# A DLRM tower on one core: interaction products cut into quarters, with other TensorE work between them, and the first block reordered

## The chip, the cores and the metric

One core of one Trainium2 chip runs the whole program. The metric is the device time of one execution in microseconds. Three runs of the kernel before gave 423.54, 425.04 and 426.76; the median is 425.04.

## The reference

For each of 2048 samples, 26 rows of 128 numbers are looked up in 26 tables and put beside a dense row of 128. All pairwise dot products of the 27 rows, with the dense row, go through a tower of three matrix products:

```python
e = stack([tbl_f[ids[:, f]] for f in range(26)])            # (2048, 26, 128)
combined = concatenate([dense[:, None, :], e], axis=1)      # 27 rows a sample
inter = einsum('bfd,bgd->bfg', combined, combined)
z = concatenate([dense, inter[:, iu, ju]], axis=1)          # upper triangle: 351 products
h = concatenate([z, dense], axis=1)                         # 607
h = maximum(h @ W_top1 + b_top1, 0)                         # 512
h = maximum(h @ W_top2 + b_top2, 0)                         # 256
y = h @ W_top3                                              # (2048, 1)
```

Everything is fp32.

## The kernel before

The batch is worked in 8 blocks of 256 samples, each of two tiles of 128. `X` holds the 27 rows of a block's samples with the 128 dimensions on the partitions. It is filled in two ways.

- **Selections.** Nine small tables (`KEPT`, 8 or 10 chunks of 125 rows) stay in SBUF, split into a high and a low part. For each of them DVE compares the ids with the row numbers (`masks`, L470: a `onehot` chunk of 125 x 256, in a ring of 20 chunks), TensorE multiplies the high and the low part of each chunk by it (`select`, L576 and L577: 16 or 20 matmuls), and ACT copies the sum into `X` (`select_out`, L346). Selection `j` of block `n` needs its masks (`s_hot`); the masks need free ring slots (`s_used`). `ids_to_psum` (L558) spreads the ids of two tables over the partitions.
- **Gathers.** POOL fetches the other 17 rows of a tile by indirect DMA (L306) into one of three slots of `rows`; with the dense row they are five groups, which TensorE transposes (`transposes`, L593) into PSUM and ACT (groups 0, 2, 4; L314) or DVE (groups 1, 3; L433) copies to `X`.

When `X` is there, `gram` (L606) makes the 27 x 27 products of each sample, in four units of 64 samples; the trace holds 128 matmul records of a 32-column stationary operand and 26 moving columns for each unit, and as many weight loads. DVE folds the results with 26 transposes into `pairs` (`fold`, L504), TensorE transposes those (`pair_transposes`, L615), ACT and DVE split them (`pairs_T_out`, `pairs_T_rest`), and `layer1`, `layer2` (L621, each product as three matmuls of high and low parts) and `layer3` (L654) follow one block later, between the selections of the next block. Layer 1 needs the weights split too (`split_weights` on ACT and on DVE), which is done once, in block 0.

The order of each engine's queue is written out by hand. On TensorE block `n` runs: selections 2 and 3, pair transposes, then four times a selection and a quarter of layer 1, the transposes of tile `2n` between selection 8, layer 2 and layer 3, selection 0 of the next block, `gram` 0 and 1 with the transposes of tile `2n+1`, selection 1 of the next block, `gram` 2 and 3. Block 0 has nine selections, then the five groups of tile 0, then selection 0 of block 1 and the same end. On DVE block 0 is: masks, two group copies, `split_weights`, masks for block 1.

Of the kernel before, what the change touches and what calls it, by code (L numbers as in the profile page):

```python
# [4 lines left out]
P = 128  # L5
# [4 lines left out]
TILE = 128  # L10
# [22 lines left out]
GROUPS_ACT, GROUPS_DVE = [0, 2, 4], [1, 3]  # L33
# [28 lines left out]
TR_BANKS = [[7, 4, 7, 4, 7], [6, 7, 6, 7, 6]]  # L62
# [3 lines left out]
M3_BANK = 5  # L66
# [13 lines left out]
def dlrm_kernel(nc, dense, ids, ids_kept, tables, w1, b1, w2, b2, w3, identity, pick, out):  # L80
# [10 lines left out]
    with ctx:  # L91
# [32 lines left out]
        pairs_T_lo = sb("pairs_T_lo", [P, NK, BLOCK], f32r)  # L124
        dense_T_hi = sb("dense_T_hi", [P, BLOCK], f32r)
        dense_T_lo = sb("dense_T_lo", [P, BLOCK], f32r)
        h1_hi = sb("h1_hi", [P, M1, BLOCK], f32r)
        h1_lo = sb("h1_lo", [P, M1, BLOCK], f32r)
# [28 lines left out]
        assert early + 8 * HID1 + 4 * NK * HID1 + 4 * M1 * HID2 <= late  # L157
# [59 lines left out]
        def moved(t, g):  # L217

            mine, s = (GROUPS_ACT, s_tr_act) if g in GROUPS_ACT else (GROUPS_DVE, s_tr_dve)
            return s, t * len(mine) + mine.index(g) + 1  # L220
# [91 lines left out]
        def _(act):  # L312
# [35 lines left out]
            def groups_out(t, *groups):  # L348
                for g in groups:
                    act.wait_ge(s_tr, tile_groups(t, g))  # L350
                    group_out(copy, t, g).then_inc(s_tr_act, 1)

            def dense_T_out(n):

                act.wait_ge(s_tr_act, (2 * n + 2) * len(GROUPS_ACT))
# [39 lines left out]
            for n in range(BLOCKS):  # L395
                if n == 0:
# [6 lines left out]
                    groups_out(0, 0, 2, 4)  # L403
                    split_weights()
                else:
                    for j in range(4):
                        select_out(n, j)
# [3 lines left out]
                    for m in range(M1):  # L411
                        select_out(n, 4 + m)
                        h1_out(n - 1, m, M1_BANKS[m])
                    groups_out(2 * n, 0)
                    select_out(n, 8)
                    for m in range(M2):
                        h2_out(n - 1, m)
                    groups_out(2 * n, 2)
                    y_out(n - 1)
                    groups_out(2 * n, 4)  # L420
                groups_out(2 * n + 1, 0, 2, 4)
                dense_T_out(n)
# [8 lines left out]
        def _(dve):  # L431
# [49 lines left out]
            def groups_out(t, *groups):  # L481
                if t % 2 == 0 and t:
                    dve.wait_ge(s_gram, UNITS * (t // 2))
# [35 lines left out]
            for n in range(BLOCKS):  # L519
# [4 lines left out]
                else:  # L524
                    for i in range(COLS):
                        fold(n - 1, i)
                    masks(n, 4, AHEAD)
                    pairs_T_rest(n - 1)
                    masks(n, 5)
                    for m in range(M1):  # L530
                        masks(n, 6 + m)
                        h1_rest(n - 1, m, M1_BANKS[m])
# [18 lines left out]
        def _(pe):  # L551
# [10 lines left out]
            def select(n, j):  # L562
                i, f = n * NS + j, KEPT[j]
                pe.wait_ge(s_hot, i + 1)
                if i % 2 and (i + 1) // 2 + 1 < NS * BLOCKS // 2:

                    ids_to_psum((i + 1) // 2 + 1)
                if n == 0:
                    pe.wait_ge(s_lo, j + 1)
                if i >= 3:  # L570
                    pe.wait_ge(s_sel_out, i - 2 if j == 2 else i - 1)
                for c in range(CHUNKS[f]):
                    hot = onehot[0:ROWS_P, chunk_number(i, c) % RING, :]
                    dst = selected(j)
                    last_c = c == CHUNKS[f] - 1
                    nc.tensor.matmul(dst, table_hi[0:ROWS_P, AT[f] + c, :], hot, start=c == 0, stop=False)  # L576
                    done = nc.tensor.matmul(dst, table_lo[0:ROWS_P, AT[f] + c, :], hot, start=False, stop=last_c)  # L577
                    done.then_inc(s_used, 1)

            def transposes(t, g0, g1):  # L580
                if t % 2 == 0 and g0 == 0 and t:

                    pe.wait_ge(s_h1_lo, M1 * (t // 2 - 1) + 1)
                for g in range(g0, g1):
                    if g == 0:
                        pe.wait_ge(s_dense[t % SLOTS], 16 * (t // SLOTS + 1))
                    count = sum(1 for col in GROUPS[g] if col)
                    pe.wait_ge(s_rows[t % SLOTS][g], 16 * count * (t // SLOTS + 1))
                    before = [h for h in range(g) if TR_BANKS[t % 2][h] == TR_BANKS[t % 2][g]]
                    if before:  # L590
                        pe.wait_ge(*moved(t, before[-1]))
                    for j, col in enumerate(GROUPS[g]):
                        last = nc.tensor.transpose(ps[:, TR_BANKS[t % 2][g], j * TILE:(j + 1) * TILE],  # L593
                                                   rows[:, t % SLOTS, GATHERED.index(col), :], ident[:, :])
                    last.then_inc(s_tr, 1)

            def wait_in_X(t):
                pe.wait_ge(*moved(t, GROUPS_ACT[-1]))
                pe.wait_ge(*moved(t, GROUPS_DVE[-1]))

            def gram(n, u):
                for j in range(UNIT):
# [6 lines left out]
                last.then_inc(s_gram, 1)  # L609
# [32 lines left out]
            def layer2(n, m):  # L642
                if m == 0:
                    pe.wait_ge(s_h1_lo, M1 * (n + 1))
                cols = slice(m * P, (m + 1) * P)
                for k in range(M1):
                    last = products(ps[:, M2_BANKS[m], 0:BLOCK], w2_hi[:, k, cols], w2_lo[:, k, cols],
                                    h1_hi[:, k], h1_lo[:, k], k == 0, k == M1 - 1)
                last.then_inc(s_m2, 1)
# [48 lines left out]
            def ahead(n, j):  # L698
                if n + 1 < BLOCKS:
                    select(n + 1, j)  # L700

# [3 lines left out]
            for n in range(BLOCKS):  # L705
                if n == 0:
                    for j in range(NS):
                        select(n, j)
                    pe.wait_ge(s_ident, 16)
                    transposes(0, 0, NG)  # L710
                    pe.wait_ge(s_pad, 1)
                else:
                    for j in (2, 3):
                        select(n, j)
                    pair_transposes(n - 1)
                    for m in range(M1):
                        select(n, 4 + m)
                        layer1(n - 1, m)
                    transposes(2 * n, 0, 1)
                    select(n, 8)  # L720
                    layer2(n - 1, 0)
                    transposes(2 * n, 1, 2)
                    layer2(n - 1, 1)
                    transposes(2 * n, 2, 4)
                    layer3(n - 1)
                    transposes(2 * n, 4, 5)
                ahead(n, 0)
                transposes(2 * n + 1, 0, 1)
                pe.wait_ge(s_sel_out, NS * (n + 1))
                wait_in_X(2 * n)  # L730
                gram(n, 0)
                transposes(2 * n + 1, 1, 3)
                if n >= 1:
                    pe.wait_ge(s_y, n)
                gram(n, 1)
                transposes(2 * n + 1, 3, 5)
                ahead(n, 1)
# [50 lines left out]
```

## Time and profile before

| | |
|---|---|
| median of 3 runs | 425.04 us |
| the profiled execution | 425.44 us |
| its span, first to last instruction | 423.6 us |
| mean granted TensorE clock | 0.948 |
| TensorE busy | 358.7 us, 85% |
| DVE, ACT, POOL busy | 310.8, 147.7, 261.3 us |

The busy time of TensorE is that of its matmul records, whose ends are modelled; "idle before" is the time from the end of one record to the start of the next, with the engine that released it, or "issue" where the profile shows none. [...] A block ends, below, where its last `gram` record gives way to the next instruction: at 79.10, 126.73, 171.70, 217.30, 269.72, 317.99, 363.86 and 407.48 us.

### The profile page before, as it was taken

What the parts mean: (1) busy time and instruction counts of PE and PEld (TensorE: products, weight loads), DVE (VectorE), ACT (ScalarE), POOL (GpSimd) and SP (SyncE); (2) the same over time, 40 slices, a digit from 0 to 9 for tenths busy, and PEclk for the clock granted to TensorE, in tenths of its full rate; (3) what the DMA queues carried; (4) which work ended last, traced back from release to release, by engine and by line L of the source; (5) the groups of instructions that cost most, each with busy time, mean ns of one, the idle gap of its engine ahead of it and who ended that gap; (6) DMA issues with size and microseconds to landing.
All of it is one profiled execution on the core that took longest, in us unless ns stands there. A gap on an engine that the chain in (4) does not pass through costs nothing.

```text
span 423.6 us, 14445 instructions
## 1 busy us (share of the span) xinstructions
PE 358.7 (85%) x6328; PEld 326.3 (77%) x6328; DVE 310.8 (73%) x931; ACT 147.7 (35%) x232; POOL 261.3 (62%) x276
## 2 busy tenths in 40 slices
PE   1756638799979998899979998799979998899758
PEld 0755537699868987798869987699868987799556
DVE  3999586787589956995785956778589956894351
ACT  3551513133424243334413343133424253233502
POOL 6777777777777777777777477772677667100000
PEclk9998959699999999999977999699999999899998
DMA  8995212121222122221222122220222112000000
GB/s 170 270 265 154 58 51 65 53 58 50 72 53 58 51 62 63 53 55 52 69 58 52 43 52 61 57 52 25 60 58 53 50 46 59 17 0 2 3 4 2
DMA packets 16338, 26.85 MB, mean 63 GB/s; under 512 B 7413, under 2 KB 10181, under 8 KB 16276
## 3 DMA queue, kind: packets, MB, share of 16 engines
q0 software_dynamic: 8704, 17.84, 16.2%
q1 hardware_dynamic: 7572, 8.09, 7.7%
q8 instruction: 50, 0.82, 0.8%
q14 instruction: 12, 0.10, 0.1%
HBM read 25.91 MB, written 0.01 MB: 61 GB/s over the span
## 4 chain that ended last, share of the span: by engine, by line
PE 72%; DVE 15%; issue 9%; ACT 2%; DMA 1%; SPq 1%
PE ps L576 17%; PE ps L577 15%; PE ps L606 12%; PE ps L621 12%; DVE onehot L470 9%; PE ps L593 8%; PE ps L558 3%; DVE pairs L504 2%; PE ps L654 2%; DVE table_lo L436 2%; DVE pairs_T_lo L436 1%; PE ps L668 1%; DMA raw<-in_tbl 1%; PE ps L615 1%; SPq L250 1%
## 5 line engine op out<-in xcount | busy, mean ns | idle before, releaser
L306 POOL DMA_INDIRECT rows<-in_tbl,idx x272 | 261.1, 960 | 100.2 <-issue 79.3
L470 DVE TENSOR_SCALAR onehot<-ps 125x256 fp32r<-125x256 f32 x608 | 206.7, 414 | 0.1
L576 PE MATMUL ps<-onehot,table_hi 125*128 125x256 f32 x608 | 166.1, 307 | 10.2 <-DVE onehot L470 8.6
L577 PE MATMUL ps<-onehot,table_lo 125*128 125x256 f32 x608 | 159.2, 296 | 0.0
L576 PEld LDWEIGHTS ps<-onehot,table_hi 125*128 125x128 f32 x608 | 124.9, 205 | 16.7 <-DVE onehot L470 11.4
L577 PEld LDWEIGHTS ps<-onehot,table_lo 125*128 125x128 f32 x608 | 125.3, 206 | 1.0 <-issue 1.0
L346 ACT COPY X<-ps 128x256 f32<-128x256 f32 x72 | 47.9, 688 | 151.3 <-PE ps L577 108.9
L433 DVE COPY X<-ps 128x512 f32<-128x512 f32 x32 | 38.1, 1192 | 63.2 <-PE ps L593 63.2
L606 PE MATMUL ps<-X 128*32 128x26 f32 x4096 | 54.2, 195 | 25.6 <-issue 22.6
L606 PEld LDWEIGHTS ps<-X 128*32 128x32 f32 x4096 | 45.2, 109 | 36.0 <-issue 31.6
L314 ACT COPY X<-ps 128x384 f32<-128x384 f32 (+1 forms) x48 | 49.1, 1028 | 55.8 <-PE ps L593 54.6
L593 PE MATMUL ps<-ident,rows 128*128 128x128 f32 x288 | 42.0, 277 | 2.2 <-ACT X L314 1.6
L504 DVE STREAM_TRANSPOSE pairs<-ps 128x64 f32<-128x64 f32 x208 | 31.4, 222 | 13.1 <-PE ps L606 12.8
L558 PE MATMUL ps<-ids_r,pick_r 10*125 10x256 f32 x72 | 19.4, 355 | 21.6 <-issue 8.8
L593 PEld LDWEIGHTS ps<-ident,rows 128*128 128x128 f32 x288 | 31.8, 140 | 6.7 <-issue 6.2
L558 PEld LDWEIGHTS ps<-ids_r,pick_r 10*125 10x125 f32 x72 | 11.7, 204 | 26.9 <-issue 10.6
L621 PE MATMUL ps<-pairs_T_hi,w1p_hi 123*128 123x256 f32 (+1 forms) x84 | 23.8, 283 | 0.0
L621 PE MATMUL ps<-pairs_T_lo,w1p_hi 123*128 123x256 f32 (+1 forms) x84 | 23.6, 281 | 0.0
L621 PE MATMUL ps<-pairs_T_hi,w1p_lo 123*128 123x256 f32 (+1 forms) x84 | 23.5, 280 | 0.0
L373 ACT ACTIVATE h_hi<-ps 128x256 fp32r<-128x256 f32 x32 | 12.3, 385 | 25.1 <-PE ps L621 20.7
L436 DVE TENSOR_TENSOR pairs_T_lo<-ps,pairs_T_hi 123x256 fp32r<-123x256 f32 (+1 forms) x24 | 8.7, 418 | 12.2 <-ACT pairs_T_hi L367 12.2
L514 DVE SCALAR_TENSOR_TENSOR h_lo<-ps,h_hi 128x256 fp32r<-128x256 f32 x32 | 13.3, 415 | 5.2 <-ACT h_hi L373 5.2
(56 smaller groups left out, 288.2 us busy)
## 6 DMA issues: line engine op xcount, KB each, us to landing
rows<-in_tbl,idx POOLq DMA_INDIRECT x272
raw<-in_tbl SPq DMA_DIRECT2D x7, 448.0 KB
raw<-in_tbl SPq DMA_DIRECT2D x2, 560.0 KB
rows<-in_dense SPq DMA_DIRECT2D x16, 64.0 KB
w1d<-in_w SPq DMA_DIRECT2D x2, 256.0 KB
w_raw<-in_w SPq DMA_DIRECT2D x1, 512.0 KB, 13.1
w1p<-in_w SPq DMA_DIRECT2D x2, 246.0 KB
raw<-in_tbl SPq DMA_DIRECT2D x7, 52.0 KB
```

Of the source, the lines that this page charges most:

```text
L306: nc.gpsimd.indirect_dma_start(out=rows[:, t % SLOTS, GATHERED.index(col), :], out_offset=None, in_=tables[col - 1], in_offset=bass.Indire ...
L314: return nc.scalar.copy(dst, src)
L346: nc.scalar.copy(X[:, :, 1 + KEPT[j]], selected(j)).then_inc(s_sel_out, 1)
L433: return nc.vector.tensor_copy(dst, src)
L470: made = nc.vector.tensor_scalar(onehot[0:ROWS_P, q % RING, :], ps[0:ROWS_P, ID_BANKS[i // 2 % 2], half], float(c), None, ALU.is_equal)
L504: nc.vector.transpose(pairs[:, :, a:a + 32], src).then_inc(s_fold, 1)
L558: last = nc.tensor.matmul(ps[0:ROWS_P, ID_BANKS[k % 2], half], pick_r[:, j, 0:ROWS_P], ids_r[:, n % 2, :], start=True, stop=True)
L576: nc.tensor.matmul(dst, table_hi[0:ROWS_P, AT[f] + c, :], hot, start=c == 0, stop=False)
L577: done = nc.tensor.matmul(dst, table_lo[0:ROWS_P, AT[f] + c, :], hot, start=False, stop=last_c)
L593: last = nc.tensor.transpose(ps[:, TR_BANKS[t % 2][g], j * TILE:(j + 1) * TILE], rows[:, t % SLOTS, GATHERED.index(col), :], ident[:, :])
L606: last = nc.tensor.matmul(ps[32 * s:32 * s + 32, GRAM_BANKS[u], j * COLS:(j + 1) * COLS], X_flat[:, a:a + 32], X[:, b, 0:COLS], start=True ...
L621: last = nc.tensor.matmul(dst, w, x, start=s, stop=e)
```

## The change

On TensorE `gram(n, u)` becomes `gram(n, u, q)`, a quarter of a unit, and other work stands between the quarters: layer 2's second half between those of unit 0, the transposes of tile `2n+1` between those of unit 1, and the selections 0 and 1 of the next block, in halves, between those of unit 2. The transposes of tile `2n` move up among selections and layer 1. In block 0 the transposes of tile 0 come after selections 3 to 7, ACT alone copies the groups of tiles 0 and 1, and the weights are split in block 1, after the folds. Layer 3 writes to PSUM bank 2, not 5. The buffers' order in SBUF follows from the later split. What is computed stays the same.

```diff
-TR_BANKS = [[7, 4, 7, 4, 7], [6, 7, 6, 7, 6]]
+TR_BANKS = [[7, 4, 7, 4, 7], [7, 6, 7, 6, 7]]
-M3_BANK = 5
+M3_BANK = 2
+        def groups_of_dve(t):
+            return GROUPS_DVE if t >= 2 else []
 # ACT, block 0
                         select_out(0, j)
-                    groups_out(0, 0, 2, 4)
+                        if 3 <= j < 3 + NG:
+                            groups_out(0, j - 3)
+                    groups_out(1, 0, 1, 2, 3, 4)
+                    dense_T_out(0)
+                    for j in range(4):
+                        select_out(1, j)
                     split_weights()
 # DVE
                     for i in range(COLS):
                         fold(n - 1, i)
+                    if n == 1:
+                        split_weights()
                     masks(n, 4, AHEAD)
                     pairs_T_rest(n - 1)
                     masks(n, 5)
...
-                groups_out(2 * n, 1, 3)
-                if n == 0:
-                    split_weights()
-                    masks(n, NS)
+                masks(n, NS)
+                if n:
+                    h1_rest(n - 1, 3, M1_BANKS[3])
+                    groups_out(2 * n, 3)
                 masks(n, NS + 1)
-                groups_out(2 * n + 1, 1)
+                if n:
+                    groups_out(2 * n + 1, 1, 3)
                 masks(n, NS + 2)
-                groups_out(2 * n + 1, 3)
                 dense_T_rest(n)
 # TensorE
-            def gram(n, u):
-                for j in range(UNIT):
+            def gram(n, u, q):
+
+                for j in range(q * UNIT // 4, (q + 1) * UNIT // 4):
...
+                pe.wait_ge(s_sel_out, NS * (n + 1))
+                wait_in_X(t)
+                for q in range(4):
+                    gram(n, 0, q)
+                    if n:
+                        layer2(n - 1, 1, q, q + 1)
+                transposes(t + 1, 0)
+                if n:
+
+                    pe.wait_ge(s_h2, M2 * (n - 1) + 1)
+                gram(n, 1, 0)
+                if n:
+
+                    pe.wait_ge(s_h2, M2 * n)
+                transposes(t + 1, 1)
+                gram(n, 1, 1)
+                transposes(t + 1, 2)
+                gram(n, 1, 2)
+                transposes(t + 1, 3)
+                gram(n, 1, 3)
+                transposes(t + 1, 4)
+                if n:
                     layer3(n - 1)
...
+                if more:
+                    select(n + 1, 0, 0, 2)
+                wait_in_X(t + 1)
+                gram(n, 2, 0)
+                if more:
+                    select(n + 1, 0, 1, 2)
+                gram(n, 2, 1)
+                if more:
+                    select(n + 1, 1, 0, 2)
+                gram(n, 2, 2)
+                if more:
+                    select(n + 1, 1, 1, 2)
+                else:
+                    last_dense(n, 0, 1)
+                gram(n, 2, 3)
+                if not more:
+                    last_dense(n, 1, 2)
+                for q in range(4):
+                    gram(n, 3, q)
```

TensorE's queue in block 1, from the end of a selection to the next one, before (L576 and L577 are selection 0 of block 2, L593 the transposes of tile 3, L606 is `gram` 0 and 1, L558 spreads ids; each matmul of `gram` in these lists is two records of the trace):

```order
L576 MATMUL ps<-onehot,table_hi 128x256
L577 MATMUL ps<-onehot,table_lo 128x256
L593 MATMUL ps<-ident,rows 128x128 x4
L606 MATMUL ps<-X 32x26 x64
L593 MATMUL ps<-ident,rows 128x128 x7
L606 MATMUL ps<-X 32x26 x64
L593 MATMUL ps<-ident,rows 128x128 x7
L558 MATMUL ps<-ids_r,pick_r 125x256 x2
```

and the transposes of tile 3 in the changed kernel (L644 is `gram`, here unit 1, L629 the transposes, L660 layer 2, L694 layer 3):

```order
L660 MATMUL ps<-h_lo,w_hi 128x256
L629 MATMUL ps<-ident,rows 128x128 x4
L644 MATMUL ps<-X 32x26 x16
L629 MATMUL ps<-ident,rows 128x128 x4
L644 MATMUL ps<-X 32x26 x16
L629 MATMUL ps<-ident,rows 128x128 x3
L644 MATMUL ps<-X 32x26 x16
L629 MATMUL ps<-ident,rows 128x128 x4
L644 MATMUL ps<-X 32x26 x16
L629 MATMUL ps<-ident,rows 128x128 x3
L694 MATMUL ps<-h_68,w_sb 1x256 x2
```

The runs of 64 have become runs of 16, with a group of transposes between each two. In the stretch behind it unit 2 and unit 3 were one run of 128, and are now three runs of 16 and one of 80.

DVE's queue at the end of block 0 and the start of block 1, before:

```order
L470 TENSOR_SCALAR onehot<-ps 125x256 x10
L433 COPY X<-ps 128x4x128 x2
L445 TENSOR_TENSOR w1d<-w1d 128x512
L436 TENSOR_TENSOR w1s_lo<-w1d,w1s_hi 128x512
L436 TENSOR_TENSOR w1p_lo<-w1p,w1p_hi 123x512 x2
L436 TENSOR_TENSOR w1p_lo<-w1p,w1p_hi 106x512
L436 TENSOR_TENSOR w_lo<-w_raw,w_hi 128x1024
L456 MEMSET pairs_T_hi 32x256
L457 MEMSET pairs_T_lo 32x256
L470 TENSOR_SCALAR onehot<-ps 125x256 x16
```

and in the changed kernel:

```order
L492 TENSOR_SCALAR onehot<-ps 125x256 x34
L458 TENSOR_TENSOR dense_T_lo<-X,dense_T_hi 128x256
L492 TENSOR_SCALAR onehot<-ps 125x256 x12
L526 STREAM_TRANSPOSE pairs<-ps 128x2x32 x26
L467 TENSOR_TENSOR w1d<-w1d 128x512
L458 TENSOR_TENSOR w1s_lo<-w1d,w1s_hi 128x512
L458 TENSOR_TENSOR w1p_lo<-w1p,w1p_hi 123x512 x2
L458 TENSOR_TENSOR w1p_lo<-w1p,w1p_hi 106x512
L458 TENSOR_TENSOR w_lo<-w_raw,w_hi 128x1024
L478 MEMSET pairs_T_hi 32x256
L479 MEMSET pairs_T_lo 32x256
L492 TENSOR_SCALAR onehot<-ps 125x256 x4
```

The masks of block 1's first selections now follow those of block 0 at once (34 are 10 of block 0 and 24 of block 1), and the weights stand between block 0's folds and the masks of block 1's selection 4.

## Rows read from the trace of the kernel before

**Rows 1.** The page, sections 1 and 3: TensorE's busy time; the instruction queue.

```profile
PE 358.7 (85%) x6328; PEld 326.3 (77%) x6328; DVE 310.8 (73%) x931; ACT 147.7 (35%) x232; POOL 261.3 (62%) x276
q8 instruction: 50, 0.82, 0.8%
```

**Rows 2.** TensorE by stretch: first to last us, length, busy (records), granted clock, DMA share, GB/s.

```profile
46.54:79.10 32.56, 17.88 (x585) 0.81 0.22 58
79.10:126.73 47.63, 44.95 (x800) 0.95 0.22 58
126.73:171.70 44.97, 42.28 (x798) 1.00 0.21 57
171.70:217.30 45.60, 42.81 (x801) 1.00 0.23 58
217.30:269.72 52.42, 46.80 (x797) 0.89 0.20 53
269.72:317.99 48.27, 45.29 (x796) 0.94 0.20 50
317.99:363.86 45.87, 42.05 (x799) 1.00 0.19 51
363.86:407.48 43.62, 39.35 (x772) 0.96 0.01 3
407.48:423.60 16.12, 10.88 (x71) 0.89 0.00 1
```

**Rows 3.** The page, groups: line, engine, operation, count; busy, mean ns; idle before.

```profile
L306 POOL DMA_INDIRECT rows<-in_tbl,idx x272 | 261.1, 960 | 100.2 <-issue 79.3
L346 ACT COPY X<-ps 128x256 f32<-128x256 f32 x72 | 47.9, 688 | 151.3 <-PE ps L577 108.9
L606 PE MATMUL ps<-X 128*32 128x26 f32 x4096 | 54.2, 195 | 25.6 <-issue 22.6
L314 ACT COPY X<-ps 128x384 f32<-128x384 f32 (+1 forms) x48 | 49.1, 1028 | 55.8 <-PE ps L593 54.6
L504 DVE STREAM_TRANSPOSE pairs<-ps 128x64 f32<-128x64 f32 x208 | 31.4, 222 | 13.1 <-PE ps L606 12.8
```

**Rows 4.** TensorE's timeline, block 0: start, length, work, count, idle before.

```profile
50.19 0.52 PE L593 MATMUL ps<-ident,rows 128*128 128x128 f32 x3 [0.63 <-ACT X L314]
59.50 0.76 PE L558 MATMUL ps<-ids_r,pick_r 10*125 10x256 f32 x2 [8.79 <-issue]
60.18 0.58 PE L576 MATMUL ps<-onehot,table_hi 125*128 125x256 f32 x1
63.71 0.60 PE L593 MATMUL ps<-ident,rows 128*128 128x128 f32 x4
64.24 0.45 PE L606 MATMUL ps<-X 128*32 128x26 f32 x31
```

**Rows 5.** DVE's timeline, block 0: the weights and the first masks behind them.

```profile
50.59 0.70 DVE L445 TENSOR_TENSOR w1d<-w1d 128x512 f32<-128x512 f32 x1
56.65 0.76 DVE L470 TENSOR_SCALAR onehot<-ps 125x256 fp32r<-125x256 f32 x2
```

**Rows 6.** TensorE's timeline, runs of products at the end of block 0.

```profile
75.18 1.82 PE L606 MATMUL ps<-X 128*32 128x26 f32 x128 [1.83 <-issue]
78.63 0.54 PE L606 MATMUL ps<-X 128*32 128x26 f32 x23 [1.63 <-issue]
```

**Rows 7.** TensorE's timeline, block 3: a short run of products, and one behind a selection.

```profile
206.41 0.45 PE L606 MATMUL ps<-X 128*32 128x26 f32 x32
211.81 0.28 PE L576 MATMUL ps<-onehot,table_hi 125*128 125x256 f32 x1
211.93 0.28 PE L577 MATMUL ps<-onehot,table_lo 125*128 125x256 f32 x1
212.14 0.24 PE L606 MATMUL ps<-X 128*32 128x26 f32 x5
```

**Rows 8.** Waits of TensorE, block 2 (126.73 to 171.70): us in total, times, longest.

```profile
PE ps L558 <- DVE onehot L470: 0.4, 1, 0.4
```

More of the change, by code:

```diff
@@ L560, in ids_to_psum, with select @@
                 last.then_inc(s_idp, 1)
-            def select(n, j):
+            def select(n, j, part=0, parts=1):
                 i, f = n * NS + j, KEPT[j]
[L564 to L572, printed above, removed]
-                    hot = onehot[0:ROWS_P, chunk_number(i, c) % RING, :]
[L574 to L595, printed above, removed]
@@ new lines, in select @@
+                last_c = CHUNKS[f] - 1
+                for c in range(CHUNKS[f] * part // parts, CHUNKS[f] * (part + 1) // parts):
+                    hot = onehot[0:ROWS_P, chunk_number(i, c) % RING, :]
+                    nc.tensor.matmul(selected(j), table_hi[0:ROWS_P, AT[f] + c, :], hot, start=c == 0, stop=False)
+                    nc.tensor.matmul(selected(j), table_lo[0:ROWS_P, AT[f] + c, :], hot,
+                                     start=False, stop=c == last_c).then_inc(s_used, 1)
@@ new lines, in wait_moved, with transposes @@
+            def wait_moved(t, g):
+                if g in groups_of_dve(t):
+                    pe.wait_ge(s_tr_dve, moved_dve(t, g))
+                else:
+                    pe.wait_ge(s_tr_act, moved_act(t, g))
+            def transposes(t, g):
+                if g == 0:
+                    pe.wait_ge(s_dense[t % SLOTS], 16 * (t // SLOTS + 1))
+                if t % 2 == 0 and t and g < 2:
+                    pe.wait_ge(s_h1_lo, M1 * (t // 2 - 1) + g + 1)
+                count = sum(1 for col in GROUPS[g] if col)
+                pe.wait_ge(s_rows[t % SLOTS][g], 16 * count * (t // SLOTS + 1))
+                same_bank = [h for h in range(g) if TR_BANKS[t % 2][h] == TR_BANKS[t % 2][g]]
+                if same_bank:
+                    wait_moved(t, same_bank[-1])
+                for j, col in enumerate(GROUPS[g]):
+                    last = nc.tensor.transpose(ps[:, TR_BANKS[t % 2][g], j * TILE:(j + 1) * TILE],
+                                               rows[:, t % SLOTS, GATHERED.index(col), :], ident[:, :])
+                last.then_inc(s_tr, 1)
@@ L603, in gram @@
+            def wait_in_X(t):
+                for g in range(NG):
+                    if t < 2 and g == NG - 1 or t >= 2 and g >= NG - 2:
+                        wait_moved(t, g)
+            def gram(n, u, q):
+                for j in range(q * UNIT // 4, (q + 1) * UNIT // 4):
                     for s in range(4):
@@ L715, in _ @@
                     pair_transposes(n - 1)
[L716 to L719, printed above, removed]
+                    select(n, 4)
+                    layer1(n - 1, 0)
+                    select(n, 5)
+                    layer1(n - 1, 1)
+                    select(n, 6)
+                    transposes(t, 0)
+                    layer1(n - 1, 2)
+                    select(n, 7)
```

126 lines of the change are left out of this document (69 added, 57 removed).

## The prediction

> **What bounds the kernel now.** I read first the table of TensorE by stretch [rows 2]. From block 1 on TensorE is busy for 42 to 47 us of each block of 45 to 52, so its queue sets the pace, and a block gets shorter only by idle time of TensorE, by its clock, or by less work. Three blocks at full clock took 44.97, 45.60 and 45.87 us and were busy for 42.28, 42.81 and 42.05: about 42.4 of work and 3.1 of idle. Block 4 (217.30 to 269.72), at a granted clock of 0.89, took 52.42. Before block 1 stands the poorest stretch: 32.56 us with 17.88 busy. Then I read the groups for what ended the idle time. The products of L606 have 25.6 us of idle before them, 22.6 of it "issue", for which no engine is to blame [rows 3]. The timeline shows how it comes: a pause of 1.83 us, 128 product records in 1.82 us, a pause of 1.63 us [rows 6]. The instruction queue brought 50 packets with 0.82 MB [rows 1], that is 16 KB or 256 instructions of 64 B each; TensorE executed 6328 matmuls and 6328 weight loads, 49.4 times 256. So 128 pairs are one packet, and I read the pauses as waits for the next packet: a packet lasts at least 75.18 to 78.63, 3.45 us, and a run of products uses one up in 1.8. Last I read block 0: TensorE stops at 50.71 for 8.79 us [rows 4], and DVE is meanwhile at the weights, from 50.59 until its next masks at 56.65 [rows 5].
>
> **Block 0.** Selection 8 ends where the transposes of tile 0 start, at 46.54 [rows 2]. Now those transposes lie between the selections, where DVE's masks set the pace, so the products wait only for ACT's copy of selection 8: 0.69 us [rows 3] and 0.2 of handing over, start 47.4 instead of 64.24 [rows 4], 16.8 us earlier. POOL needs 0.96 + 79.3 / 272 = 1.25 us for each gather [rows 3]; the 34 of tiles 0 and 1 are issued in 42.5 us, a few us after the start, and the last group of tile 1 is transposed near 53. From 47.4: unit 0, 1.8; a group of transposes, 0.5; five copies by ACT alone at 1.03 [rows 3] and the last hand-over, 5.4, which cover the quarters of unit 1 and the first half selection; that is 55.1. Then four half selections less the one done, three quarters between them and a run of 160 records: 3 x 1.05 + 3 x 0.45 + 2.2 = 6.7, so 61.8; packets, by the pace above, about 1.6 in this dense stretch. The block ends at 63.4 instead of 79.10: **15.7 us gained**.
>
> **A block at full clock.** The work of 42.4 stays. Added are switches: 12 runs of products instead of 3, nine more. A run of 32 records took 0.45 us with the last record's own 0.195 in it, so 0.26 from first to last start, 8 ns each [rows 3, 7], where 128 took 1.82 - 0.195, 12.7 ns each [rows 6]: the queue was filled while the transposes ran. The first 32 records of each run thus give back 0.15 to 0.17. Entering costs: a product starts 0.21 after the last selection matmul where the selection's own pace is 0.12 [rows 7], 0.09; for leaving I take twice that, 0.2, which no row shows alone. Each added run costs 0.29 - 0.17 = 0.12, nine of them 1.1 us. Between the ends, nothing and 2 us (no giving back), I stay at 1.1. Waits for masks stay at 0.4 in most blocks [rows 8], say 0.35, since DVE's order there is the same. The packets: unit 0 with layer 2 between its quarters is 140 pairs in 3.2 us, where the pace wants 3.8; unit 1 with 18 transposes is 146 pairs in 4.0, enough; unit 2 with two selections takes over 5; the last run, 160 pairs in 2.2 us, loses between nothing and 1.6 by where the packet's border falls. Together I take 0.9 of the bounds 0 and 2.7 (what a block has now). **44.75 us** (42.4 + 1.1 + 0.35 + 0.9).
>
> [...]
>
> Covers: ACT's last copy for unit 0 (group 4) and DVE's (group 3) are hidden by layer 2's first half, 12 x 0.12 = 1.4 us, against copies of about 1.0 [rows 3] that start with it or earlier; if they were late, unit 0 would wait. In unit 1 each copy has a transpose and two quarters, about 1.5, before its bank is needed again. DVE has 310.8 / 8 = 38.9 us of work in a block, block 0's tables and weights included [rows 1], less than 44.75. The two waits for layer 2's results before unit 1 are met by ACT's 0.5 us each. POOL issues 34 gathers in 42.5 us, without slot waits at this pace, and its last 272 x 1.25 = 340 us after its first; tile 15 is transposed near 370.
>
> **The weights.** In block 1 selections 2 and 3 (4.3 us) cover the folds (31.4 / 8 = 3.9 us [rows 3]), pair transposes follow (0.8), and selection 4 waits for masks behind the weights: 56.65 - 50.59 = 6.1 us of DVE time [rows 5], ACT's share inside it. DVE's masks are just in time there already [rows 8], so all of it lies on the path: **6.1 us lost**. The idle time will bring the clock down: after the 8.79 us pause now, 16 selection matmuls took 60.18 to 63.71, 3.53 us [rows 4] against 16 x 0.12 = 1.92, at half clock. I take 1.8 us.
>
> **The sum.** Block 1: 44.75 + 6.1 + 1.8 = 52.65 against 47.63, 5.0 lost. Blocks 2 to 6: 5 x 44.75 = 223.75 against 363.86 - 126.73 = 237.13, 13.4 gained; some 7.3 of that is the clock, since blocks 4 and 5 were busy for 46.80 and 45.29 instead of 42.4 [rows 2], and I expect no fall where the stalled double run of units 2 and 3 is gone. Block 7: 39.35 + 1.1 + 0.9 less 0.6 of clock = 40.8 against 43.62, 2.8 gained. The 16.12 us behind it stay. 15.7 - 5.0 + 13.4 + 2.8 = 26.9 us. From 425.44, the profiled execution, that gives 398.5; the median of the runs is 0.4 lower, so **398 us**.
>
> **The rivals.** (1) The pauses are no waits for packets, or stay as long: 2.6 a block instead of 0.9, 7 blocks, 12 us, **410 us**. For it: the last run, 160 pairs, is still longer than a packet. Against: the even spacing, and pauses that now stand 128 pairs apart [rows 6]. Chance 0.12. [...] (2) The clock falls at block ends as before, 7.3 us: **405 us**; the last run is 160 records with little else. 0.17. (3) Copies come late in units 0 and 1, 1 us a block: **405 us**; their margins are some tenths of a us. 0.08. (4) Switches cost nothing and packets are hidden: up to (1.1 + 0.9) x 7 = 14 us better, **384 to 393 us**. 0.13. (5) POOL sets the pace: by the 340 above it leaves 20 us and more, so it could only stop a larger gain. 0.02. (6) Slower: thin products spread among the transposes, layer 2 and selections bring the clock to half through that whole stretch. It holds 32 selection matmuls, 12 of layer 2, 18 transposes and ids, 7.6 us at full clock, so 7.6 lost in each of 7 blocks: 398 + 53 = **451 us**; it decides from 26.9 / 7 = 3.8 us a block. Against: blocks 2, 3 and 6 have products and transposes in turns already, and kept 1.00 [rows 2]. 0.03. (7) The forecast: 0.45.
>
> **Range and chances.** The forecast's own unknowns (packets 0 to 2.7, switches 0 to 2 in each block) reach some 12 us to each side in full, half of that in likelihood; with (2), (3), (4) and part of (1): **387 to 410 us**. A measurement of this kernel can tell 1% from no change, so faster means below 420.8: all cases but (6) and a sum of mishaps: 0.95; within 1% 0.02; slower 0.03.
>
> **What would show it.** The products of block 0 start near 47, that block ends near 63. TensorE idles about 6 us before selection 4 of block 1, released by the masks, with a granted clock of 0.50 behind it. Blocks 2 to 6 take 44 to 45.5 each at a clock of 1.00; the "issue" time before the products falls from 22.6 to about 7. Wrong would be: products that wait for a copy into X in every block, pauses of 1.2 to 1.8 us twice a block still, or a clock below 0.95 in blocks 2 to 6.

## The result and the profile after

| | before | changed |
|---|---|---|
| median | 425.78 us (4 runs) | 399.7 us (4 runs, 398.31 to 401.5) |
| the profiled execution, its span | 425.44, 423.6 us | 401.5, 399.7 us |
| mean granted clock | 0.948 | 0.974 |

The ratio is 0.9397, with an interval of 0.934 to 0.9453. Here and below medians are over all executions of a kernel, while ratios and their intervals leave out those in the slower state, over 1.5% above its fastest. First the page's busy times (share of the span, instructions), the granted clock in 40 slices, the instruction queue, and the group of the products; they answer to [rows 1, 3].

```profile
PE 360.4 (90%) x6328; PEld 322.0 (81%) x6328; DVE 306.0 (77%) x927; ACT 149.8 (37%) x236; POOL 260.4 (65%) x276
PEclk9999799689999999999999999999999999999989
q8 instruction: 50, 0.82, 0.9%
L644 PE MATMUL ps<-X 128*32 128x26 f32 x4096 | 58.4, 194 | 4.3 <-issue 2.0
```

TensorE has as many matmuls as before and is busy for as long (360.4 us, 358.7 before), and the queue still brings 50 packets. What went is idle time: the products had 25.6 us of it ahead of them, 22.6 "issue", and have 4.3, 2.0 of it "issue". The same by stretch, cut as [rows 2] are: length, busy time (records), granted clock, DMA share, GB/s. At any one time the granted clock is either 1.00 or 0.50 in all 14 traces, called full and half clock here; in the kernel before one selection matmul follows another after 0.12 us at 1.00 and after 0.21 at 0.50 (medians).

```profile
0.00:48.69 48.69, 29.60 (x183) 0.93 0.77 195
48.69:65.42 16.73, 14.82 (x564) 1.00 0.23 59
65.42:119.28 53.86, 47.02 (x800) 0.90 0.23 57
119.28:163.64 44.36, 43.64 (x799) 1.00 0.22 57
163.64:208.29 44.65, 44.03 (x794) 1.00 0.24 59
208.29:253.50 45.21, 43.47 (x798) 1.00 0.23 58
253.50:298.40 44.90, 44.15 (x806) 1.00 0.23 58
298.40:342.70 44.30, 43.61 (x791) 1.00 0.23 57
342.70:383.50 40.80, 39.14 (x774) 1.00 0.03 8
383.50:399.70 16.20, 10.95 (x73) 0.89 0.01 2
```

Against [rows 2], block 0 ends 13.7 us earlier, block 1 is 6.2 us longer, blocks 2 to 6 are 13.7 shorter (237.13 to 223.42), block 7 is 2.8 shorter, the rest 0.1 longer: 23.9 us, the difference of the spans. Blocks 2 to 6 now differ by 0.9 us among themselves, where they differed by 7.5, and all have a clock of 1.00.

The one poor block is block 1. TensorE's timeline at its start (start, length, work, count, idle before), and DVE's beside it:

```profile
69.77 0.83 PE L654 MATMUL ps<-ident,pairs 128*123 128x128 f32 x6
77.09 0.78 PE L586 MATMUL ps<-ids_r,pick_r 10*125 10x256 f32 x2 [6.49 <-DVE onehot L492]
```

```profile
69.55 0.65 DVE L467 TENSOR_TENSOR w1d<-w1d 128x512 f32<-128x512 f32 x1
...
73.60 1.22 DVE L458 TENSOR_TENSOR w_lo<-w_raw,w_hi 128x1024 fp32r<-128x1024 f32 x1
75.62 1.42 DVE L492 TENSOR_SCALAR onehot<-ps 125x256 fp32r<-125x256 f32 x4
```

DVE splits the weights from 69.55 on and makes its next masks from 75.62; TensorE waits from 70.60 to 77.09 for the first of them. Behind the wait the next 28 matmuls run at a granted clock of 0.50, in 6.36 us (below, at the weights).

### The profile page after: what moved, and what is told of

Same layout as the page of the kernel before. It is cut to its first block, busy times and chain, and to the rows that moved or that the text cites. A ratio compares the mean times of both kernels' runs of the same rounds, so it can differ in the third digit from the quotient of the medians.

```text
span 399.7 us, 14473 instructions
## 1 busy us (share of the span) xinstructions
PE 360.4 (90%) x6328; PEld 322.0 (81%) x6328; DVE 306.0 (77%) x927; ACT 149.8 (37%) x236; POOL 260.4 (65%) x276
## 4 chain that ended last, share of the span: by engine, by line
PE 70%; DVE 9%; issue 1%; ACT 1%; ACTq 0%
PE ps L660 16%; PE ps L607 15%; PE ps L608 13%; PE ps L644 11%; PE ps L629 8%; DVE pairs L526 5%; DVE onehot L492 4%; PE ps L586 3%; PE ps L694 2%; PE ps L708 1%; PE ps L654 1%; PE ps L724 1%; DVE pairs_T_lo L458 0%; ACT dense_T_hi L369 0%; DVE dense_T_lo L458 0%
## 5 line engine op out<-in xcount | busy, mean ns | idle before, releaser
L607 PE MATMUL ps<-onehot,table_hi 125*128 125x256 f32 x608 | 160.9, 300 | 8.4 <-DVE onehot L492 8.3
L608 PE MATMUL ps<-onehot,table_lo 125*128 125x256 f32 x608 | 153.2, 288 | 0.8 <-issue 0.8
L607 PEld LDWEIGHTS ps<-onehot,table_hi 125*128 125x128 f32 x608 | 119.3, 196 | 17.7 <-DVE onehot L492 9.8
L608 PEld LDWEIGHTS ps<-onehot,table_lo 125*128 125x128 f32 x608 | 119.8, 197 | 0.0
L455 DVE COPY X<-ps 128x512 f32<-128x512 f32 x28 | 33.3, 1189 | 45.2 <-PE ps L629 45.2
L644 PEld LDWEIGHTS ps<-X 128*32 128x32 f32 x4096 | 45.7, 110 | 21.0 <-issue 11.3
L644 PE MATMUL ps<-X 128*32 128x26 f32 x4096 | 58.4, 194 | 4.3 <-issue 2.0
L323 ACT COPY X<-ps 128x384 f32<-128x384 f32 (+1 forms) x52 | 54.2, 1051 | 16.8 <-PE ps L629 16.1
L629 PE MATMUL ps<-ident,rows 128*128 128x128 f32 x288 | 45.2, 279 | 0.7
L586 PE MATMUL ps<-ids_r,pick_r 10*125 10x256 f32 x72 | 18.6, 342 | 19.2 <-DVE onehot L492 13.7
L629 PEld LDWEIGHTS ps<-ident,rows 128*128 128x128 f32 x288 | 32.1, 141 | 2.5 <-issue 0.2
L660 PE MATMUL ps<-pairs_T_hi,w1p_hi 123*128 123x256 f32 (+1 forms) x84 | 24.0, 286 | 0.0
L660 PE MATMUL ps<-pairs_T_hi,w1p_lo 123*128 123x256 f32 (+1 forms) x84 | 23.8, 284 | 0.0
L660 PE MATMUL ps<-pairs_T_lo,w1p_hi 123*128 123x256 f32 (+1 forms) x84 | 23.8, 283 | 0.0
L660 PE MATMUL ps<-h_hi,w_hi 128*128 128x256 f32 x56 | 19.2, 343 | 0.0
L392 ACT ACTIVATE h<-ps,b_sb 128x256 f32<-128x256 f32 x16 | 7.6, 475 | 28.4 <-PE ps L660 26.4
```

The lines of the kernel that those rows point to most:

```text
L323: return nc.scalar.copy(dst, src)
L455: return nc.vector.tensor_copy(dst, src)
L586: last = nc.tensor.matmul(ps[0:ROWS_P, ID_BANKS[k % 2], half], pick_r[:, j, 0:ROWS_P], ids_r[:, n % 2, :], start=True, stop=True)
L607: nc.tensor.matmul(selected(j), table_hi[0:ROWS_P, AT[f] + c, :], hot, start=c == 0, stop=False)
L608: nc.tensor.matmul(selected(j), table_lo[0:ROWS_P, AT[f] + c, :], hot, start=False, stop=c == last_c).then_inc(s_used, 1)
L644: last = nc.tensor.matmul(ps[32 * s:32 * s + 32, GRAM_BANKS[u], j * COLS:(j + 1) * COLS], X_flat[:, a:a + 32], X[:, b, 0:COLS], start=True ...
```

## The experiments

Two questions were put to the chip. Where does the gain of the blocks come from: from cutting the units (which of them, how finely), from the new order, or from where the packets happen to fall? And what do block 0 and the weights give and cost? My theory was the prediction's: a run of products outruns the supply of packets, and the weights' wait is the whole of what block 1 loses. The rival to the first: the pauses are tied to something else in the kernel, and moved by chance. The rival to the second: part of the wait would have come anyway.

### e1: the new order, each unit in one piece

```diff
-                for q in range(4): gram(n, 0, q); layer2(n - 1, 1, q, q + 1)
+                for q in range(4): gram(n, 0, q)
+                layer2(n - 1, 1)
...
-                gram(n, 2, 0) ... select(n + 1, 1, 1, 2) ... gram(n, 2, 3)
+                select(n + 1, 0); select(n + 1, 1)
+                wait_in_X(t + 1)
+                for q in range(4): gram(n, 2, q)
```

(Unit 1 likewise: two transposes before it and three behind. The diffs here are written shorter than the code.)

> The changed kernel with each unit of 64 samples in one run again (128 records; units 2 and 3 one run of 256), everything else in its new place. Packets theory: pauses ended by nothing (issue) come back before the products, one to three a block of 0.7 to 1.9 us, 128 pairs apart, 15 to 20 us in all where the changed kernel has 2.8; nine runs a block fewer give back 0.12 each, so a block takes 45 to 46 us instead of 44.7, and the clock may fall again at some block ends: 404 to 414 us. Rival, the moved transposes and the copies did it and not the cutting: no new pauses, 399 us or a little less.

Measured: 411.05 us (409.25 to 416.48), the kernel before 422.58 on the same chip, ratio 0.9711 (0.9646 to 0.9776). The waits of TensorE (us in total, times, longest), its timeline at the end of a block, and that block's window:

```profile
PE ps L644 <- issue: 12.2, 11, 2.4
```

```profile
347.89 1.52 PE L644 MATMUL ps<-X 128*32 128x26 f32 x156
351.81 1.04 PE L644 MATMUL ps<-X 128*32 128x26 f32 x100 [2.40 <-issue]
```

```profile
304.87:352.78 47.91, 44.52 (x798) 0.93 0.19 50
```

and the window of block 3, which kept full clock:

```profile
164.30:208.28 43.98, 42.84 (x800) 1.00 0.22 58
```

With the units whole, the pauses are back at the block ends, in the run of 256 records that units 2 and 3 now make, and the clock falls to 0.50 behind five of the block ends (from 118.0, 210.2, 257.9, 305.7 and 353.5 us on, for 6.8 us the fourth time and for 3.4 the others). So the order alone does not give the gain of the blocks: 11 to 13 of the 26 us are lost again (by the medians, by the ratios). It does give part: the issue time is 14.5 us in all (12.2 and two single waits), where it was 24 before (22.6 ahead of the products, and two single waits); how much of that is the order and how much where the packets' borders fall can't be read from one kernel. Block 3 also gives the price of the cuts: TensorE is busy for 42.84 us in it, as before (42.81), and for 44.03 in the changed kernel, so the added work comes with the nine more runs and not with the new order. Less its one pause of 0.36, e1's block took 43.62 against 44.65: 0.11 us for a run.

### e11 and e12: which units have to be cut

e11 leaves units 0 and 1 whole and cuts unit 2; e12 cuts units 0 and 1 and leaves units 2 and 3 in one run.

```diff
e12
-                gram(n, 2, 0) ... select(n + 1, 0, 1, 2) ... gram(n, 2, 3)
+                select(n + 1, 0); select(n + 1, 1)
+                wait_in_X(t + 1)
+                for q in range(4): gram(n, 2, q)
```

> The changed kernel with units 0 and 1 whole, only unit 2 cut. Six runs a block fewer, at 0.05 to 0.12 us each 2.4 to 5.8 us less; pauses before units 0 and 1 as in the kernel with all units whole, some 3 us more in all. 396 to 401 us, and no fall of the clock at block ends, since the run of 256 records stays cut.

> The changed kernel with units 2 and 3 one run of 256 records again, units 0 and 1 cut. If that run is where pauses and falls of the clock come from, it takes most of what the kernel with all units whole lost: 406 to 411 us, with falls of the clock at the ends of blocks. If the cut of units 0 and 1 counts as much, 402 to 405 us.

Measured: e11 401.21 us (398.28 to 404.83), ratio 0.9356 (0.9254 to 0.9458); e12 409.51 us (405.72 to 413.97), ratio 0.9565 (0.9438 to 0.9693). TensorE's waits in e11, then in e12, and e12's timeline at the end of block 2:

```profile
PE ps L644 <- issue: 5.5, 7, 1.3
```

```profile
PE ps L644 <- issue: 10.7, 8, 2.0
```

```profile
160.33 2.46 PE L644 MATMUL ps<-X 128*32 128x26 f32 x165
164.09 1.42 PE L644 MATMUL ps<-X 128*32 128x26 f32 x91 [1.30 <-issue]
```

The run of 256 records is where the pauses come from, and with it a clock of 0.50 behind two block ends (from 164.7, for 6.8 us, and from 304.7, for 3.4); one more pause, of 1.2 us, stands in a selection. Leaving units 0 and 1 whole, runs of 128 records, brings the issue time from 2.8 to 7.5 us (5.5, 1.4 and 0.6) and no half clock at a block's end, and in time it can't be told from the changed kernel: e11's interval holds 0.9397 (its median is 0.2 us above what I had expected). Most of what cutting gives is in unit 2.

### e4: halves for quarters

```diff
-                for q in range(4): gram(n, 0, q); layer2(n - 1, 1, q, q + 1)
+                gram(n, 0, 0); gram(n, 0, 1); layer2(n - 1, 1, 0, 2)
+                gram(n, 0, 2); gram(n, 0, 3); layer2(n - 1, 1, 2, 4)
```

(Units 1 and 2 likewise, so that the last run has 192 records.)

> The changed kernel with units cut in halves (64 records), fewer switches, and the last run of a block 192 records instead of 160. Switches theory: five runs a block fewer, 0.12 us each, about 4 us less in all if no pause comes back. Packets theory: pauses of 0.5 to 1.5 us come back in about every block's last run, 4 to 10 us more. Both together: 397 to 405 us, with issue time before the products of 5 to 12 us.

Measured: 399.72 us (397.06 to 403.2), ratio 0.9504 (0.9435 to 0.9573); its issue time is 6.1 us. Blocks without a pause took 43.8 to 44.2 us, 0.2 to 0.5 less than the changed kernel's, for six runs of products a block fewer (6 against 12; the expectation says five): 0.03 to 0.09 us for a switch. Blocks 4 and 5 had pauses of 1.63 and 0.88 and took 46.05 and 44.99. What the switches give back, the pauses take; in time, the intervals of e4 and of the changed kernel overlap.

### e2: block 0 as it was

All transposes of tile 0 behind the nine selections, ACT and DVE sharing the copies, the weights split in block 0 again; the rest as in the changed kernel.

```diff
-                        if 3 <= j < 3 + NG:
-                            transposes(0, j - 3)
+                    for g in range(NG):
+                        transposes(0, g)
...
-                    if n == 1:
-                        split_weights()
```

> The changed kernel with block 0 as it was: nine selections, then the transposes of tile 0, copies by both ACT and DVE, weights split in block 0. The 6.5 us wait of TensorE in block 1 and its half clock go (53.9 to about 44.7, 9 us), and block 0 gets longer: products start near 52 instead of 48.7, and the first half selection waits for masks behind the weights until about 59.5, so block 0 ends at 67 to 69 instead of 65.4. Theory that the later weights cost more than they saved: 391 to 395 us. Rival, the reordered block 0 is worth the 14 us that the two traces show at its end: about 405 to 410 us.

Measured: 404.99 us (403.74 to 405.64), ratio 0.9592 (0.9539 to 0.9645). I had expected 391 to 395. Its windows for block 0 from the first product on and for block 1, then TensorE's timeline in block 0 and DVE's:

```profile
51.82:76.71 24.89, 20.10 (x564) 0.61 0.22 58
76.71:121.10 44.39, 43.89 (x801) 1.00 0.22 58
```

```profile
63.30 0.66 PE L625 MATMUL ps<-ident,rows 128*128 128x128 f32 x2 [4.14 <-DVE X L451]
```

```profile
56.69 5.39 DVE L488 TENSOR_SCALAR onehot<-ps 125x256 fp32r<-125x256 f32 x16
61.99 1.16 DVE L451 COPY X<-ps 128x512 f32<-128x512 f32 x1
```

Block 1 lost its wait, 44.39 us instead of 53.86. Block 0 ended at 76.71, 11.3 later than in the changed kernel, and not the 2 to 4 I had reckoned with: DVE's copy of a group of tile 1 stands behind the weights and 16 mask instructions, TensorE waits 4.14 us for it, and the clock is at 0.50 until 71.5. So the new block 0 is worth more than the later weights cost. The long wait is for a copy by DVE, which makes none in the changed kernel's block 0; but e2 puts all three parts of the old block 0 back at once, and how much each of them costs is not shown.

### e3 and e6: the weights in idle time

In the changed kernel DVE has 6.94 us of idle time in block 0, from 50.46 to 57.40, while TensorE makes the products. Here the weights are split there, ACT's part behind its copies of selections 6 and 7 and DVE's in that idle time; block 1 has none of it.

```profile
57.40 1.42 DVE L492 TENSOR_SCALAR onehot<-ps 125x256 fp32r<-125x256 f32 x4 [6.94 <-PE ps L608]
```

```diff
+                        if j == 6:
+                            split_weights()
...
-                    if n == 1:
-                        split_weights()
...
                 if n:
                     groups_out(2 * n + 1, 1, 3)
+                else:
+                    split_weights()
```

> The changed kernel with the weights split in block 0 where ACT and DVE stand idle: ACT's high parts between its copies near 41 to 47 us, DVE's low parts after the second selection's masks, near 50 to 57 us. TensorE's wait of 6.5 us before selection 4 of block 1 goes, and with it the half clock behind it: block 1 takes about 44.7 instead of 53.9 us, block 0 stays at 65.4: 390 to 392 us. Rival, the masks of block 1 come late now and block 0 loses some of it: 394 to 397 us.

Measured: 391.94 us (390.4 to 392.77), ratio 0.928 (0.9229 to 0.9331), the fastest so far. To have the wait's price exactly, the changed kernel and this one were run again on one chip, as e5 and e6.

> The changed kernel itself, on the chip of the next three kernels, so that they can be compared: 0.940 of the kernel before, 397 to 400 us.

> The kernel with the weights split in the idle time of block 0, beside the changed kernel on one chip. If the 6.5 us wait and the half clock behind it are the whole difference, it is 8.5 to 9.5 us faster than the changed kernel; if the order of block 0's end gives part of it back, 4 to 7.

Measured: e5 399.8 us (397.33 to 400.36), ratio 0.9379 (0.9344 to 0.9414); e6 391.81 us (391.07 to 391.99), ratio 0.9206 (0.9186 to 0.9226). Windows of blocks 0 and 1, of e5 and of e6:

```profile
47.76:64.41 16.65, 14.49 (x565) 1.00 0.23 59
64.41:117.67 53.26, 46.46 (x800) 0.90 0.22 57
```

```profile
47.50:63.96 16.46, 14.49 (x564) 1.00 0.21 54
63.96:108.30 44.34, 43.86 (x801) 1.00 0.22 58
```

Block 1 is 8.9 us shorter, the medians 8.0 and the profiled spans 8.5. Blocks 2 to 6 are equal (223.63 and 223.61 us), and block 7 with the rest took 0.9 us longer in e6, at a lower mean clock (0.94 against 0.97); so the whole gain is at or just under the 8.5 to 9.5 that I had expected. The weights' wait and the half clock behind it were nearly the whole difference between block 1 and its neighbours, and no other long wait takes their place: 0.28 us are left. In block 0 DVE fits the work in:

```profile
49.86 1.88 DVE L460 TENSOR_TENSOR w1p_lo<-w1p,w1p_hi 123x512 fp32r<-123x512 f32 x3
...
54.28 1.42 DVE L496 TENSOR_SCALAR onehot<-ps 125x256 fp32r<-125x256 f32 x4
```

This version, 391.8 us, beats both kernels.

### e7: the weights in idle time, and halves

e3's and e4's edits together.

> The same with units cut in halves. By the two looks so far (blocks without a pause 0.2 to 0.5 us shorter, pauses of 1.0 to 1.6 us more in three of the blocks) the two effects cancel: within 2 us of the kernel with quarters. If switches weigh more than the pauses, 2 to 4 us faster.

Measured: 393.42 us (387.52 to 395.82), ratio 0.9173 (0.9097 to 0.925) from two of the four executions, which overlaps e6's. Its issue time is 5.5 us against e6's 3.0. Whether halves or quarters are better is not told apart.

### e8 to e10: 64 matmuls more in front

Does a pause belong to a place in the kernel or to a number of instructions? Before the first selection 64 small matmuls, each with a weight load, are added, into a PSUM bank that isn't read yet, and nothing else is changed: in the kernel before (e8, a single execution, and e9, four), and in the changed one (e10).

```diff
+            for _ in range(64):
+                nc.tensor.matmul(ps[:, 7, 0:32], pick_r[:, 0, :], ids_r[:, 0, 0:32], start=True, stop=True)
             for n in range(BLOCKS):
```

> The kernel before with 64 small matmuls (64 pairs of instructions, into a bank that is overwritten later) ahead of the first selection, where TensorE waits anyway. Packets theory: the pauses stay at the same instruction numbers of TensorE's queue (matmul records 1227, 1481, 1985, 2239, 2743, 2997 and so on) and so come 64 pairs earlier in the program; in a run of 256 product records they sit at another place. Rival, the pauses belong to a place in the program (a bank, the end of a unit, a copy): they move to record numbers 64 higher. The time stays within 5 us of the kernel before either way.

> The kernel before with the 64 small matmuls again, timed, since one execution of it took 443.37 us. If the place of the packets' borders sets how many pauses there are and how often the clock falls, it stays at 1.03 to 1.05 of the kernel before, 437 to 445 us; if that one execution was an outlier, 423 to 428 us.

> The changed kernel with the same 64 small matmuls. If cutting the runs made it nearly independent of where the borders fall, it stays within 4 us of the changed kernel, 396 to 404 us, with 2 to 8 us of issue time before the products. If the changed kernel only had lucky borders, it loses like the kernel before, 408 to 417 us.

Measured: e8 443.37 us in its one execution, outside what I had expected; e9 436.87 us (434.03 to 438.85), ratio 1.0222 (1.0122 to 1.0322), between the two expectations; e10 408.27 us (405.92 to 411.4), ratio 0.9591 (0.9503 to 0.9678), above what my theory gave and inside the 408 to 417 of its rival, that the changed kernel only had lucky borders. The end of block 2 in TensorE's timeline, of the kernel before and of e9:

```profile
167.08 2.19 PE L606 MATMUL ps<-X 128*32 128x26 f32 x167
170.57 1.20 PE L606 MATMUL ps<-X 128*32 128x26 f32 x89 [1.30 <-issue]
```

```profile
171.46 1.33 PE L606 MATMUL ps<-X 128*32 128x26 f32 x103
174.56 2.05 PE L606 MATMUL ps<-X 128*32 128x26 f32 x128 [1.76 <-issue]
178.01 0.57 PE L606 MATMUL ps<-X 128*32 128x26 f32 x25 [1.41 <-issue]
```

Before, the pause stood behind 167 of the 256 products of units 2 and 3; with 64 matmuls ahead it stands behind 103, 64 fewer, and a second has come into the run 128 records later. Counted from the program's first matmul, the pauses of the kernel before stand at records 468, 595, 723, 1227, 1481, 1985, 2239, ... (20 of them), those of e8 at 469, 723, 1227, 1481, 1608, 2113, 2239, 2367, ... (23). One of each aside, they are on one lattice for both kernels, in steps of 126 to 128, though the second's work is shifted by 64. With the weight loads and TensorE's own waits counted too (6328 + 6328 + 167 instructions in the kernel before) the steps are even: the pauses stand behind instructions 961, 1218, 1474, 2498, 3010, 4034, 4546, ... before and behind 962, 1474, 2498, 3010, 3265, 4291, 4546, 4802, ... in e8, whole multiples of 256 apart to within 2, and the same goes for all 14 traces. Such a pause thus belongs to the count of instructions, not to a buffer, an engine or a step of the work. The exception, of 0.61 us, stands at record 5720 before, off the lattice, and at 5784 in e8 and e9: it moved with the work, and is something else.

The traces tell more than the spacing, as they hold each packet of the instruction queue. In the kernel before two start between 69 and 79 us:

```profile
q8 instruction: 2, 0.03, 1.2%
```

The first came in from 72.76 to 73.69, and the pause of 1.83 us ended at 75.18; the second from 76.31 to 77.33, and the pause of 1.63 us ended at 78.63 [rows 6]. A packet has 16384 bytes, which is 64 for each of 256 instructions, and took 0.9 to 1.7 us. It is the same for every such pause of the 14 traces, 137 without the exception and without the 8.79 us of [rows 4]: each ended 1.19 to 1.61 us after a packet had landed, while from the packet's start it was 2.17 to 2.97. At the exception the last packet had landed 9.2 us before (16 and more in e8 and e9). So the pauses are waits for instructions, shown by two ways that don't rest on each other.

What the shift costs is less clean. The 64 matmuls were not as small as I took them for:

```profile
6.36 13.67 PE L706 MATMUL ps<-ids_r,pick_r 10*128 10x32 f32 x64
```

They took 0.21 us each. The windows there give a granted clock of 1.00, but the selection matmuls right behind go at 0.21 us too, which is their pace where the granted clock is 0.50 (0.12 where it is 1.00 in the blocks), so the clock of that stretch is open:

```profile
6.36:20.03 13.67, 13.67 (x66) 1.00 1.07 258
```

```profile
20.33 0.41 PE L577 MATMUL ps<-onehot,table_lo 125*128 125x256 f32 x1
20.55 0.41 PE L576 MATMUL ps<-onehot,table_hi 125*128 125x256 f32 x1
```

Block 0 ended 3.1 us later (82.23 against 79.10). The median of e9 is 8.7 us over the kernel before on its chip, so some 6 us are left for the borders and the clock behind them: 29.0 us of issue time instead of 24, and a mean clock of 0.937 instead of 0.948. In e10 the profiled execution is 5.6 us longer than e5's: 3.2 in block 0, 2.4 in the blocks behind, where the issue time is 5.2 instead of 3.7 us and the clock falls behind no block. By the ratios, though, e10 loses as much as e9 does (0.9591 to 0.9379, 2.1%, against 2.2%); both stand beside a kernel before that took 423 to 434 us on that chip. That the changed kernel suffers less from a shift than the one before is thus not shown, and that part of its gain is the luck of where the borders fall is not ruled out. Luck alone it is not: e10 is still 4% faster than the kernel before, and 6% faster than e9, which has the same 64 matmuls, with 5.2 us of issue time against 29.0.

## Why the prediction held, and which of its terms did not

The profiled execution took 401.5 us where the sum gave 398.5: 3.0 us more, 2.0 of it in block 0, 1.2 in block 1, -0.3 in blocks 2 to 6, and 0.1 in the rest. The medians are 399.7 and 398.

**Block 0: the step held, its end was 2.0 us early.** The products start at 48.69, not at 47.4, the block ends at 65.42, not at 63.4. Selection 8 ended at 47.93 instead of 46.54, since the clock was at 0.50 from 39.1 to 45.9 (before from 39.7 to 43.1), and I had taken the end from [rows 2] unchanged; the hand-over took 0.76 (0.69 and 0.2 said). From first product to last it was 16.73 us against 16.0 said, with pauses of 1.06 and 0.43 us (1.6 said for packets). On e5's chip the block ended at 64.41, so about 1 us of the miss is the spread between executions.

**A block at full clock: 44.68 us against 44.75, by errors that cancel.** That the sum came out to 0.1 us is luck. The mean busy time of blocks 2 to 6 is 43.78 us, 1.4 over the 42.4 of before; said was 1.1 for the switches. What a switch costs shows where a quarter stands between two selection matmuls:

```profile
156.52 0.28 PE L608 MATMUL ps<-onehot,table_lo 125*128 125x256 f32 x1
156.73 0.45 PE L644 MATMUL ps<-X 128*32 128x26 f32 x32
157.11 0.38 PE L607 MATMUL ps<-onehot,table_hi 125*128 125x256 f32 x1
```

The product starts 0.21 behind the selection matmul, as [rows 7] had it; the next selection matmul starts 0.59 behind the one before the quarter, and is itself 0.1 longer than its kind. Less 0.12 for a matmul's own pace and 32 x 0.0127 = 0.41 for the products in a long run, that is 0.16 us a switch, or 1.4 for nine. e1 gives 0.11 and e4 0.03 to 0.09, so the 0.12 of the prediction lies among them. Its upper bound was too low, though: with nothing given back, nine runs at 0.29 come to 2.6 us, not to 2. In both traces a run's first 32 records do start faster than the rest, 8.5 ns apart in 127 of 129 runs, where records 33 to 128 are 14 apart (median over the longer runs). That it comes from a queue that was filled during the transposes was my estimate, which no run tests: behind selections and behind pauses it is the same 8.5. The packets took less than said: in blocks 1 to 6 the profile has one pause, of 0.8 us, so 0.13 a block in place of 0.9 (bounds 0 and 2.7): this is the term that was mis-sized. Ahead of the products the issue time is 2.0 us, 2.8 over the whole span, where about 7 was said. The masks took 0.4 a block (0.35 said). The remaining idle time, some 0.3 us a block in gaps with no one wait behind them, had no term.

**The clock: held.** I expected no fall where the run of units 2 and 3 is broken up, worth 7.3 us in blocks 2 to 6. None fell; with the run put back it fell behind five blocks (e1) and two (e12), each time behind a block end with pauses. Not every such pause has a fall behind it, so the association is shown, and what decides it is open.

**The weights: the right place, the price too low.** The wait is 6.49 us, 6.1 said with the usual 0.4 for masks apart: right. The half clock cost 2.8 us, not 1.8: the 30 matmuls from the wait to the end of layer 1's first quarter took 6.65 us (77.09 to 83.74), and in e6, at full clock, 3.87 (69.41 to 73.28). I had taken 1.8 from the 16 selection matmuls behind block 0's pause [rows 4]. TensorE's windows of the kernel before, and then of the changed one, show what differed:

```profile
50.71:53.38 2.67, 0.00 (x0) 1.00 0.18 49
53.38:59.50 6.12, 0.00 (x1) 0.50 0.20 54
59.50:63.62 4.12, 4.12 (x18) 0.50 0.20 52
```

```profile
70.60:73.21 2.61, 0.00 (x0) 1.00 0.19 50
73.21:77.09 3.88, 0.00 (x0) 0.50 0.21 53
77.09:83.45 6.36, 6.36 (x28) 0.50 0.21 53
```

The clock was at 0.50 for 10.2 us in both, and fell 2.7 and 2.6 us into the pause. Before, 6.1 us of that passed in idle time, where it costs nothing, and 4.1 in work; here the pause was shorter, and 6.4 fell on work. Said 7.9 for wait and clock, measured 8.9 by e5 against e6. I should have laid the whole low stretch over the shorter pause, not the work that stood behind the longer one.

**Block 7 and the tail: held.** 40.80 against 40.8, 16.20 against 16.12.

**The rivals.** (1) and (2), pauses and falls that stay, did not come, but e1 and e12 show them both when units 2 and 3 are one run. (3) Copies: no wait for one in blocks 1 to 6. (4) Switches for nothing: no, 1.4 us a block; but its other half, packets that are hidden, nearly came. (5) POOL: no. (6) The clock in mixed stretches: 1.00 in every block but block 1. What the 50 packets cost TensorE in issue time is 2.8 us in the changed kernel and 24 in the one before: there 128 pairs ran in 1.82 us [rows 6], while the two packets that ended the pauses around them landed 3.64 us apart (73.69 and 77.33), so in that run the supply was the slower one.

## What to carry to other kernels

The long runs of tiny TensorE instructions were bound here by the supply of instructions (128 products in 1.82 us, packets 3.64 us apart). In a kernel with such runs look for idle time with "issue" as its releaser that stands a fixed number of instructions apart, and put heavier instructions between pieces of the run, first of all in the longest run (here unit 2 and 3, 256 products; with runs of 128 in units 0 and 1, e11, the issue time was 7.5 us against 2.8, and the time could not be told apart). One-off work such as splitting weights belongs into a queue's idle time: 6 us of it ahead of masks that are just in time cost 8.9 us, the same work some 20 us earlier cost nothing. And with 64 matmuls more at the start all pauses but one stood elsewhere in the work, and e9, less the added work's own time, lost some 1.4%: a difference of that size between two such kernels may be the merit of neither.

## What the runs showed of the hardware that I had not expected

- Where the pauses stand is set by the count of matmuls from the program's start, in steps of 126 to 128 matmuls, or 256 instructions with weight loads and waits; 64 added matmuls moved one by exactly 64 products (167 to 103), and made the kernel 2.2% slower (1.0122 to 1.0322), about a third of it the added work itself.
- Each of 137 pauses ended 1.19 to 1.61 us after a packet of 16384 bytes of instructions had landed.
- 64 matmuls with 32 moving columns took 13.67 us, 0.21 us each, no less than the selection matmuls with 256 columns right behind them. Each had the same weights loaded again.
- Half clock lasted far longer in e2 than those 10.2 us: with waits of 0.98, 0.55 and 1.10 us ahead of the first products and one of 4.14 among them, it held from 51.0 to 71.5 us, with TensorE busy for 15.17 of them.

```profile
51.03:71.51 20.48, 15.17 (x356) 0.50 0.22 59
```
